# Softmax of a graph layer: POOL takes two elementwise steps over from DVE, and three sums are added in another order

**Trace summary.** How to read it: one execution, slowest core, us unless ns; L and a number is a source line. 1 busy time by engine, 2 the same in 40 slices (tenths; PEclk the granted TensorE clock), 3 DMA queues, 4 the chain that set the end, 5 groups by cost and what they waited for, 6 DMA issues and landing times. The chain is left out here.

```text
span 3542.1 us, 37952 instructions
## 1 busy us (share of the span) xinstructions
PE 2239.8 (63%) x10698; PEld 1516.4 (43%) x10698; DVE 2172.7 (61%) x3732; ACT 1236.0 (35%) x2634; POOL 1355.8 (38%) x1405
## 2 busy tenths in 40 slices
PE   1333334459858659958756976876996888111375
PEld 1333333335546435535534544643553555100365
DVE  3444455577646566746647755647874666766598
ACT  0222222234322214422213422212433555655487
POOL 4556555510155520045550035551005553577200
PEclk9566565569965659965667986556997889555698
DMA  2233323311134301124410113420222222122364
GB/s 55 79 86 84 80 78 88 88 37 47 50 80 103 80 15 39 48 61 102 102 38 23 46 47 96 107 61 21 78 77 55 62 64 55 49 69 72 112 201 145
DMA packets 336332, 255.24 MB, mean 72 GB/s; under 512 B 175728, under 2 KB 284591, under 8 KB 336106
## 3 DMA queue, kind: packets, MB, share of 16 engines
q1 hardware_dynamic: 292222, 204.02, 19.4%
q0 software_dynamic: 43904, 48.80, 6.8%
HBM read 132.22 MB, written 124.48 MB: 72 GB/s over the span
## 5 line engine op out<-in xcount | busy, mean ns | idle before, releaser
L1029 POOL DMA_INDIRECT edge<-table,row_of_source x588 | 561.9, 956 | 1062.3 <-POOLq L820 663.1
L968 PE MATMUL banks<-scaled_t,w_heads 128*64 128x512 f32 x784 | 380.1, 607 | 0.0
L913 DVE TENSOR_TENSOR_SCAN wide<-keep,wide,banks 64x512 f32<-64x512 uint8 x196 | 249.6, 1273 | 185.4 <-issue 159.2
L1168 ACT ACTIVATE wide<-h_new 64x512 f32<-64x512 f32 x147 | 92.6, 630 | 714.5 <-DVE h_new L1115 565.7
L1259 POOL DMA_INDIRECT edge<-table,row_of_x x196 | 188.3, 961 | 379.5 <-POOLq L820 243.0
L1070 PE MATMUL banks<-wide,w_row 128*64 128x512 f32 x294 | 260.8, 988 | 44.8 <-DVE h_new L1115 32.5
L1092 PE MATMUL banks<-w_node,n_norm_t 65*128 65x64 f32 x784 | 164.4, 379 | 193.0 <-ACT n_norm_t L1184 148.4
L201 POOL DMA_INDIRECT edge<-in_x_dram,src_row x196 | 191.6, 977 | 239.2 <-DMA x_dst<-got 172.3
L1077 PEld LDWEIGHTS banks<-w_edge_full,wide 128*128 128x128 f32 x1176 | 228.3, 288 | 117.4 <-issue 106.6
L946 ACT ACTIVATE ring<-wide 128x512 f32<-128x512 f32 x196 | 123.6, 631 | 425.9 <-DVE wide L913 425.9
L1077 PE MATMUL banks<-w_edge_full,wide 128*128 128x72 f32 x1176 | 236.1, 370 | 53.2 <-DVE self_logit L1125 50.1
(11 more groups left out here) (295 smaller groups left out, 4641.4 us busy)
## 6 DMA issues: line engine op xcount, KB each, us to landing
node_rows<-x_out SPq DMA_DIRECT2D x97, 256.0 KB
wide<-node_rows SPq DMA_DIRECT2D x48, 512.0 KB, 3.8
table<-chain_rows SPq DMA_DIRECT2D x147, 136.0 KB
table<-rows SPq DMA_DIRECT2D x147, 136.0 KB, 2.2
nodes<-in_x_dram SPq DMA_DIRECT2D x97, 128.0 KB
table<-x_out SPq DMA_DIRECT2D x97, 128.0 KB
out_dram<-n_soft SPq DMA_DIRECT2D x48, 256.0 KB, 2.2
sources<-src_pad SPq DMA_DIRECT2D x49, 196.0 KB
```

The source lines that it names most:

```text
L913: v.tensor_tensor_scan(out=wide[0:D, bass.ds(g * GE + 1, GE)], data0=keep[:, s], data1=bank[2 + s][0:D], initial=wide[0:D, bass.ds(g * GE, ...
L968: last = t_.matmul(bank[2 + s][0:D], w_heads[:, l, pair], scaled_t[:, s, pair], start=pair == 0, stop=pair == 1)
L1029: pool.indirect_dma_start(out=edge[:, at_tile], out_offset=None, in_=tables[l], in_offset=bass.IndirectOffsetOnAxis(ap=row_of_source[:, at ...
```

**Timings so far.**

| what | value |
|---|---|
| time, median of 3 runs | 3531.1 us (3521.91 to 3533.54) |
| time of the profiled execution | 3544.04 us |
| its span | 3542.1 us |
| PE busy | 2239.8 us (63%) |
| DVE busy | 2172.7 us (61%) |
| ACT busy | 1236.0 us (35%) |
| POOL busy | 1355.8 us (38%) |
| granted TensorE clock, mean | 0.729 |

**Task.**

```python
e = jax.nn.leaky_relu(el[src_e] + er[dst_e], NEG_SLOPE)
m = jax.ops.segment_max(e, dst_e, num_segments=N_NODES)
ex = jnp.exp(e - m[dst_e])
denom = jax.ops.segment_sum(ex, dst_e, num_segments=N_NODES)
alpha = ex / denom[dst_e]
msg = alpha[:, :, None] * fs[src_e]
rst = jax.ops.segment_sum(msg, dst_e, num_segments=N_NODES)
```

**Patch.** After the maximum is known, POOL subtracts it from the own logits (before: the second of two subtractions on DVE). When both exponentials are there, POOL subtracts the incoming ones from the own ones (before: on DVE, between the scans and `chain_ends(1, ...)`). DVE adds `rev` to `fwd` in place first, waits for POOL's result, and adds the two. Three semaphores are new.

```diff
--- before.py
+++ after.py
@@ -694,6 +694,9 @@
                 chained = sem(st, f"chained_{l}")
                 carry_t = sem(st, f"carry_t_{l}")
                 shifted = sem(st, f"shifted_{l}")
+                highest_set = sem(st, f"highest_set_{l}")
+                own_shifted = sem(st, f"own_shifted_{l}")
+                own_taken = sem(st, f"own_taken_{l}")
                 exped = sem(st, f"exped_{l}")
                 alpha_q = sem(st, f"alpha_q_{l}")
                 alpha_t = sem(st, f"alpha_t_{l}")
@@ -751,16 +754,15 @@
                     take_carry(0)
                     for side in range(2):
                         link(v.scalar_tensor_tensor(out=both, in0=reach[:, 1, side], scalar=carry[:, side:side + 1], in1=both, op0=ALU.add, op1=ALU.max))
-                    for n in range(2):
-                        v.tensor_tensor(logit[:, n], logit[:, n], both, ALU.subtract).then_inc(shifted, 1)
+                    v.sem_inc(highest_set, 1)
+                    v.tensor_tensor(logit[:, 0], logit[:, 0], both, ALU.subtract).then_inc(shifted, 1)
                     v.wait_ge(exped, 1)
                     local(keep_q, ALU.mult, ALU.add, 0.0, raised[:])
-                    v.wait_ge(exped, 2)
-                    link(v.tensor_tensor(both, logit[:, 1], raised[:], ALU.subtract))
                     v.wait_ge(scanned, 4)
                     chain_ends(1, ALU.mult, ALU.add, 0.0)
+                    link(v.tensor_tensor(fwd[:], fwd[:], rev[:], ALU.add))
+                    v.wait_ge(own_taken, 1)
                     link(v.tensor_tensor(both, both, fwd[:], ALU.add))
-                    link(v.tensor_tensor(both, both, rev[:], ALU.add))
                     take_carry(1)
                     for side in range(2):
                         link(v.scalar_tensor_tensor(out=both, in0=reach[:, 0, side], scalar=carry[:, side:side + 1], in1=both, op0=ALU.mult, op1=ALU.add))
@@ -772,6 +774,13 @@
                         v.wait_ge(alpha_t, n + 1)
                         link(v.tensor_copy(to[:, :, b0:b1], bank[4 + n][:, 0:(b1 - b0) * Q].rearrange("p (b s h) -> p s b h", s=CH, h=H)))
 
+                @block.gpsimd
+                def _(pool):
+                    pool.wait_ge(highest_set, 1)
+                    pool.tensor_tensor(logit[:, 1], logit[:, 1], both, ALU.subtract).then_inc(own_shifted, 1)
+                    pool.wait_ge(exped, 2)
+                    pool.tensor_tensor(both, logit[:, 1], raised[:], ALU.subtract).then_inc(own_taken, 1)
+
                 @block.scalar
                 def _(s_):
                     for n in range(2):
@@ -780,11 +789,11 @@
                             s_.wait_ge(logit_t, 2 * n + m + 1)
                             s_.activation(logit[:, n, m * GE:m * GE + cols], bank[2 * n + m][0:Q, 0:cols], ACT.Copy).then_inc(logit_ready, 1)
                     for n in range(2):
-                        s_.wait_ge(shifted, n + 1)
+                        s_.wait_ge(own_shifted if n else shifted, 1)
                         s_.activation(raised[:] if n == 0 else logit[:, n], logit[:, n], ACT.Exp).then_inc(exped, 1)
                     s_.wait_ge(denominator, 1)
                     s_.activation(fwd[:], both, ACT.Ln).then_inc(log_ready, 1)
-                    s_.wait_ge(shifted, 3)
+                    s_.wait_ge(shifted, 2)
                     s_.activation(logit[:, 0], logit[:, 0], ACT.Exp).then_inc(alpha_q, 1)
 
                 @block.tensor
```

**Estimate beforehand.** DVE's chain was taken to set the time in the four softmax blocks. Gains of 0 and about 0.3 us, less 0.05 us for a signal, gave some 0.25 us a layer, 1 us in four: likeliest 3530 us, range 3522 to 3541.

**After the run.** New time over old: 1.0067, so slower.

The changed kernel took 3558.08 us in the median of ten runs (3542.56 to 3571.01), against 3535.76 us for the kernel before in as many. The ratio is 1.0067, with a 95% interval of 1.0047 to 1.0087: slower, where the prediction had 3530 us and a range that ended at 3541.

What follows compares the result with a forecast made beforehand.

Steps and rivals of the forecast that it cites:

- the overlap of POOL's two operations with DVE's: Softmax blocks: POOL's shift and subtraction run beside DVE's chain, taking two DVE operations of about 1.07 us out of each.
- way to slower: Softmax blocks: POOL gives way to DVE's scans, DVE waits 2.7 us a layer, kernel 3541 us; over 0.3% slower: 0.11.
- the less likely case: Softmax blocks: the two scans hold POOL back, its subtraction ending near 760.7; judged less likely from the 0.60 us row.
- The price of POOL's operation: Softmax blocks: a POOL operation of 896 columns takes an estimated 2.74 us, from 0.60 us for 196 columns.
- POOL's result in time: Softmax, layer 1: POOL's subtraction ends at 756.75, DVE needs it at about 757.95, leaving 1.2 us of room.
- The gains: Softmax blocks: 0 for the hidden second shift, about 0.3 us for the partly hidden subtraction, in each of four layers.
- The additional signal on DVE: Softmax blocks: one signal more on DVE may cost 0.05 us a layer.

**Why the prediction was wrong.**

**The main cause.** The step that failed is the overlap of POOL's two operations with DVE's. The prediction asked only what POOL would suffer from DVE and whether POOL would be in time. It took DVE's own durations as fixed, and so put what POOL's work does to DVE at nothing, also in its way to slower. The runs show that it works both ways, and that DVE's part is the loss. With both subtractions on POOL, DVE's backward scan took 3.83 us instead of 2.00 in every layer, and its forward scan 2.80 instead of 2.02 (layer 1) or its shift 3.01 instead of 1.09 (layers 2 to 4). These come to 13.9 us. The four softmax blocks took 133.8 us instead of 120.7, 13.0 us more, with DVE having two operations less in each. With only the shift (the subtraction of the maximum) on POOL they were 5.9 us longer, with only the subtraction of the exponentials 6.2 us. With the order of the sums changed alone and no work on POOL the kernel took 3543.14 us against 3541.53 us and its blocks were unchanged.

**What the turns hang on.** With only the subtraction of the exponentials on POOL and the scans' input read from PSUM instead of SBUF, the backward scan went from 3.83 to 1.99 us beside the same POOL operation, and the blocks from 6.2 us longer to 1.3 us shorter than before. So in these blocks a DVE operation with two inputs in SBUF and a POOL operation on SBUF exclude each other, and a scan with a single input there doesn't. The Trainium skill has both in "SBUF — State Buffer", section "Who interferes with whom": DVE's second SBUF input comes through a read interface that it shares with GpSimd (POOL), the shared ports are an exclusive lock, and the order of issue decides who blocks; a DVE instruction with at most one SBUF input does not contend with GpSimd outside certain fast modes. The softmax traces agree, either way round: POOL's operation of about 2.07 us measured 3.03 us where DVE's shift of 1.09 us went first, and DVE's shift 3.01 us where POOL went first.

**The row that misled.** The prediction took a POOL operation of 0.60 us beside a running scan of the message stage as evidence that scans don't get in POOL's way. These are the rows, from the timeline of the kernel before:

```profile
775.92 1.27 DVE L913 TENSOR_TENSOR_SCAN wide<-keep,wide,banks 64x512 f32<-64x512 uint8 x1 [3.15 <-PE banks L968]
776.33 2.44 POOL L871 TENSOR_TENSOR tiles_before<-tiles_before,equal_to 128x196 f32<-128x196 f32 x1
...
777.12 1.19 DVE L906 TENSOR_TENSOR scaled<-edge,alpha 128x1024 f32<-128x1024 f32 x1
...
778.81 1.27 DVE L913 TENSOR_TENSOR_SCAN wide<-keep,wide,banks 64x512 f32<-64x512 uint8 x1 [0.49 <-PE banks L968]
...
778.86 0.60 POOL L872 TENSOR_TENSOR tiles_before<-tiles_before,own_row 128x196 f32<-128x196 f32 x1
...
780.01 0.41 DVE L921 COPY rows<-banks 128x272 f32<-128x272 f32 x1
```

The observation was right and the inference wrong. That scan reads one of its two long inputs in SBUF (`keep`) and the other in PSUM (`banks`; `wide` is its start value, one column); the softmax scans read both in SBUF (`fwd<-gates,raised`). The row that pointed the right way was the other one, a POOL operation of 2.44 us near a DVE operation with two SBUF inputs (`scaled<-edge,alpha`), and it was given to the less likely case.

That row says more than the prediction read from it. POOL's operation began 0.79 us before DVE's, inside a scan of the same kind as the one beside the 0.60 us row, and with 0.60 us would have been done at 776.93; it ended at 778.77, 0.46 us after DVE's tensor_tensor. The row of 0.60 us has a copy from PSUM next on DVE, this one a two-input tensor_tensor. The trace of the changed kernel has another such case, in which POOL comes before that tensor_tensor (1.60 us, for 1.19 above) but still not before the scan is over:

```profile
777.06 1.27 DVE L922 TENSOR_TENSOR_SCAN wide<-keep,wide,banks 64x512 f32<-64x512 uint8 x1 [2.26 <-PE banks L977]
777.24 1.54 POOL L880 TENSOR_TENSOR tiles_before<-tiles_before,equal_to 128x196 f32<-128x196 f32 x1
...
778.26 1.60 DVE L915 TENSOR_TENSOR scaled<-edge,alpha 128x1024 f32<-128x1024 f32 x1
```

In each of the eight traces of this study (the kernel before, the changed one twice, five variants) one POOL operation of this stage in layer 1 begins inside such a scan, at least 0.05 us after the scan's start, with the tensor_tensor next on DVE. It is held each time, until 0.45 us or more behind the scan's end: 1.48 to 2.44 us for operations that take 0.60 or, once, 0.35 alone. With a copy from PSUM next, none is. By the rule above the scan alone wouldn't hold POOL. So a scan with one SBUF input isn't safe company where a two-input operation follows at once; how the turn is given there, these runs don't show.

**The price of POOL's operation.** It was estimated at 2.74 us, in proportion to 0.60 us for 196 columns. Undisturbed it took 2.06 to 2.08 us for 896 columns. The ratio to DVE's 1.09 us is 1.9; the Trainium skill, "GPSIMD Engine Reference", section "Engine selection", has about 2 for elementwise work with two inputs, and these runs agree.

**POOL's result in time.** The prediction held POOL's second result to be ready before DVE asks for it, and that came true: POOL's subtraction ended at 755.44 us in layer 1, and DVE came for it at 760.06. DVE never waited for it. For that reason the way to slower that the prediction named, in which POOL starves behind the scans and DVE then waits 2.7 us for the result, did not happen. That its 11 us lie close to the 13 us that the blocks lost is chance: the loss sits inside DVE's own operations.

**The gains.** The prediction had 0 us for the shift, which ran under ACT's exponential, and 0.3 us for the subtraction, and both are right in size. From the end of the backward scan to the next step of DVE it was 1.02 us before and is 0.72 us now, the rest being TensorE's transposed ends. With the subtraction of the exponentials alone on POOL and the scans kept out of the turns, the four blocks were 1.3 us shorter than before (1 us was forecast). The additional signal on DVE, put at 0.05 us, measured about 0.1 us: in layer 1 the last row before the shift ends 0.14 us ahead of it with the signal (748.52 and 748.66 us) and 0.03 us before the change (749.09 and 749.12). Layer 2 of the changed kernel adds up from these: 1.92 + 1.83 + 0.11 - 0.30 = 3.56 us, and the block is 3.57 us longer. A 0.04% gain was put at the risk of a 0.37% loss (13.0 of 3542 us).

**What stays open.** The first ten runs had the changed kernel 0.67% slower (0.47 to 0.87%), the twelve later ones 0.41% (0.18 to 0.64%). The blocks account for 0.37%, inside the second interval and below the first. Whether some microseconds more are lost outside them isn't settled: in the profiled executions the stages outside the blocks took 0.8 us more than before in one execution of the changed kernel and 13.8 us more in the other, with none of their code changed. Part of the miss is also the starting point: the forecast started from 3531.1 us, the median of three runs of the kernel before, where ten gave 3535.76.

**What to carry to other kernels.**

Before work is moved from DVE to POOL, look at what DVE does meanwhile. If its operations have two inputs in SBUF, as the scans and shifts here, the two engines take turns, and DVE's path gets longer by up to POOL's duration (1.83 to 1.92 us of 2.07 here); where the scans had one input in PSUM, they ran side by side. Look also at DVE's next operation: POOL was held beside a one-input scan where a two-input operation came next. And when a row is used as evidence that two engines don't disturb each other, check that its operands lie where those of the case lie, not only that the operation has the same name.

Ask also what the moved operations cost where they were. Here they were already hidden, one wholly under ACT's 0.95 us exponential and one for two thirds under TensorE.

**What the runs showed of the hardware.**

- Two operations that start at the same time (within 0.01 us in the trace) get the turn in either order: with the same program, DVE went first in layer 1 and POOL in layers 2 to 4 in one execution of the changed kernel, and DVE in layers 1 and 2 in another. With only the shift on POOL the block is 0.9 us longer where DVE goes first and 2.0 us where POOL does, so the same code has two lengths.
- The time spent waiting for the turn is in the duration of the row, not in idle time. A row that is longer than its twin (3.83 and 2.00 us for the same scan of 112x896) is the sign; its row names no idle time and nobody waited for.
- A scan that reads its 112x896 float32 input from PSUM takes as long as one that reads it from SBUF: 2.02 and 2.02 us forward, 1.99 and 2.00 us backward.
